# One product in and one out for a state-space layer: halves exchanged by transfers, the direct term by transposes

### What is the reference?

```python
# layer 0: attention and feed-forward, then, for x of 4 x 512 x 256, P = 64 complex states:
y_mod = _ln(y) * (1 + scale_a) + shift_a
Bu = einsum('bld,pd->blp', y_mod, B_bar)              # B_bar complex
xs = scan(x_t = Lam_bar * x_(t-1) + Bu_t)             # along l
a_y = 2.0 * einsum('blp,dp->bld', xs, C).real + D_diag * y_mod
y = y + gate_a * a_y
y_norm = _ln(y) * (1 + scale_c) + shift_c
y_mod = y_norm * (1 + scale_ff) + shift_ff
return y + gate_ff * (gelu(y_mod @ W1 + b1) @ W2 + b2)
```

### What does the change do?

The input is multiplied by one matrix only. ACT copies the product to SBUF, two transfers exchange its halves, and DVE multiplies by cosine and by the sine (whose table now carries the sign), adds, and scans; the state is exchanged in the same way and combined to one operand, which meets one output matrix. The direct term is the normalised input scaled on ACT by `DIRECT` and transposed by TensorE into the accumulating bank. The sum of the rotation moves from POOL to DVE, the bias of the output waits for the S5 input, and the S5 steps stand at other places of the frame. The transfers are issued by SyncE.

```diff
+                DIRECT[:, part] = DG * AB[:, 2, part]        # once, at the set-up; the sine table times sgn
# SyncE
+            def halves_swapped(to, of, done):
+                for h in range(2):
+                    sp.dma_start(to[NS * h:NS * (h + 1), :], of[NS * (1 - h):NS * (2 - h), :]).then_inc(done, 16)
+            def s5_swaps(j):
+                alone(sp, s5["bu_out"], j + 1)
+                halves_swapped(BU_SWAPPED, BU, s_bu)
+                alone(sp, s5["scan"], j + 1)
+                halves_swapped(STATE_SWAPPED, STATE, s_state)
# POOL
-                for i in range(2):
-                    g.tensor_tensor(WGF[:, i, :], WC[:, i, :], GATE_A[j], ALU.mult).then_inc(s5["wgf"], 1)
-                for k in range(KT):
-                    g.tensor_tensor(DGF[:, k, :], IDENT[:, :], DG[:, k, j], ALU.mult).then_inc(s5["wgf"], 1)
+                g.tensor_tensor(WGF, WC, GATE_A[j], ALU.mult).then_inc(s5["wgf"], 1)
...
-                output_bias(f, layer)
+                if not with_s5:
+                    output_bias(f, layer)
                 if with_next:
                     ln_rstd_pool(pool, norm_next(f, with_s5))
+                if with_s5:
+                    alone(pool, s5["xn_ready"], 2 * f)
+                    output_bias(f, layer)
...
-                if with_s5:
-                    alone(pool, s5["t2"], f)
-                    g.tensor_tensor(ROT, T1, T2, ALU.add).then_inc(s5["rot"], 1)
# ACT
                     if with_s5 and ft == 3:
-                        act.wait_ge(s5["wgf"], 4 * j + 4)
-                        a.activation(WG[:, 0, :, :], WGF[:, :, :], ACT.Copy).then_inc(s5["wg_hi"], 1)
-                        a.activation(DGP[:, 0, :, :], DGF[:, :, :], ACT.Copy).then_inc(s5["wg_hi"], 1)
-                    if with_s5 and ft == 5:
-                        for m in range(2):
-                            act.wait_ge(s5["cyf"], 2 * j + (m + 1))
-                            a.activation(CYP[:, m, 0, :], CYF[:, m, :], ACT.Copy).then_inc(s5["cy_hi"], 1)
+                        for k in range(KT):
+                            a.activation(XND[:, k, :], bank[T_BANK + k], ACT.Identity,
+                                         bias=DIRECT[:, 1, k, j], scale=DIRECT[:, 0, k, j]).then_inc(s5["xnd"], 1)
+                    if with_s5 and ft == 4:
+                        act.wait_ge(s5["bu_full"], j + 1)
+                        a.activation(BU, bank[S5_BANK], ACT.Copy).then_inc(s5["bu_out"], 1)
+                        act.wait_ge(s5["wgf"], j + 1)
+                        a.activation(WG[:, 0, :], WGF, ACT.Copy).then_inc(s5["wg_hi"], 1)
+                    if with_s5 and ft == 7:
+                        act.wait_ge(s5["cyx"], j + 1)
+                        a.activation(CYP[:, 0, :], CYX, ACT.Copy).then_inc(s5["cy_hi"], 1)
# DVE
                 if ft == 4:
-                    dve.wait_ge(s5["bu_full"], 2 * j + 1)
-                    v.tensor_tensor(T1, bank[S5_BANK], TAB_C, ALU.mult).then_inc(s5["t1"], 1)
-                    dve.wait_ge(s5["bu_full"], 2 * j + 2)
-                    v.tensor_tensor(T2, bank[S5_BANK + 1], TAB_S, ALU.mult).then_inc(s5["t2"], 1)
-                    dve.wait_ge(s5["wg_hi"], 2 * j + 2)
-                    lo_of(WG[:, 1, :, :], WGF[:, :, :], WG[:, 0, :, :]).then_inc(s5["wg_lo"], 1)
-                    lo_of(DGP[:, 1, :, :], DGF[:, :, :], DGP[:, 0, :, :]).then_inc(s5["wg_lo"], 1)
-                if ft == 5:
+                    dve.wait_ge(s5["bu_out"], j + 1)
+                    v.tensor_tensor(T1, BU, TAB_C, ALU.mult).then_inc(s5["t1"], 1)
+                    dve.wait_ge(s5["wg_hi"], j + 1)
+                    lo_of(WG[:, 1, :], WGF, WG[:, 0, :]).then_inc(s5["wg_lo"], 1)
+                    dve.wait_ge(s_bu, 32 * j + 32)
+                    v.tensor_tensor(T2, BU_SWAPPED, TAB_S, ALU.mult).then_inc(s5["t2"], 1)
+                    dve.wait_ge(s5["t2"], j + 1)
+                    v.tensor_tensor(ROT, T1, T2, ALU.add).then_inc(s5["rot"], 1)
                     dve.wait_ge(s5["rot"], j + 1)
                     v.tensor_tensor_scan(STATE, mag.to_broadcast([P, S]), ROT, 0.0, ALU.mult, ALU.add)\
                         .then_inc(s5["scan"], 1)
+                if ft == 5:
                     dve.wait_ge(s5["scan"], j + 1)
-                    v.tensor_tensor(CYF[:, 0, :], STATE, TAB_C, ALU.mult).then_inc(s5["cyf"], 1)
-                    v.tensor_tensor(CYF[:, 1, :], STATE, TAB_S, ALU.mult).then_inc(s5["cyf"], 1)
+                    v.tensor_tensor(CYC, STATE, TAB_C, ALU.mult).then_inc(s5["cyc"], 1)
                 if ft == 6:
-                    for m in range(2):
-                        dve.wait_ge(s5["cy_hi"], 2 * j + (m + 1))
-                        lo_of(CYP[:, m, 1, :], CYF[:, m, :], CYP[:, m, 0, :]).then_inc(s5["cy_lo"], 1)
+                    dve.wait_ge(s_state, 32 * j + 32)
+                    v.tensor_tensor(T1, STATE_SWAPPED, TAB_S, ALU.mult).then_inc(s5["cys"], 1)
+                    dve.wait_ge(s5["cys"], j + 1)
+                    v.tensor_tensor(CYX, CYC, T1, ALU.subtract).then_inc(s5["cyx"], 1)
+                if ft == 7:
+                    dve.wait_ge(s5["cy_hi"], j + 1)
+                    lo_of(CYP[:, 1, :], CYX, CYP[:, 0, :]).then_inc(s5["cy_lo"], 1)
# TensorE
-                for m in range(2):
-                    parts(bank[S5_BANK + m], [(WB[:, p, 2 * m + k, :], XN2[:, k, q, :]) for k in range(KT)])
+                parts(bank[S5_BANK], [(WB[:, p, k, :], XN2[:, k, q, :]) for k in range(KT)])
...
-                    parts(into[:, c0:c0 + D], [(CYP[:, m, p, at], WG[:, q, m, :]) for m in range(2)], stop=False)
                     for k in range(KT):
-                        op = parts(into[:, c0 + k * P:c0 + (k + 1) * P], [(XN2[:, k, p, at], DGP[:, q, k, :])],
-                                   start=False, stop=k == KT - 1)
+                        nc.tensor.matmul(into[:, c0 + k * P:c0 + (k + 1) * P], XND[:, k, at], IDENT[:, :],
+                                         start=tt % 2 == 0 and k == 0, stop=False, is_transpose=True)
+                pe.wait_ge(s5["wg_lo"], j + 1)
+                pe.wait_ge(s5["cy_lo"], j + 1)
+                for tt in range(TT):
+                    op = parts(into[:, c0:c0 + D], [(CYP[:, p, at], WG[:, q, :])], start=False)
...
                     if with_next and ft == 5:
+                        if with_s5:
+                            pe.wait_ge(s5["xnd"], 2 * f)
                         transpose_norm(norm_next(f, with_s5), ffn["t_full"])
```

More of the change, by code:

```diff
@@ L135, in cond_seq_kernel @@
 def cond_seq_kernel(nc, x, vecs, cond, wmod, bgate, wqkv, bv, wo, bo, w1_0, w2_0, b2_0,
-                    b_st, b_sw, c_st, c_sw, w1_1, w2_1, b2_1, out):
+                    b_st, b_sw, c_st, w1_1, w2_1, b2_1, out):
     ctx = ExitStack()
@@ L149, in cond_seq_kernel @@
         XN2 = sb("XN2", [P, KT, 2, S], F32R)
-        CYP = sb("CYP", [P, 2, 2, S], F32R)
+        CYP = sb("CYP", [P, 2, S], F32R)
         WQ = sb("WQ", [P, 3072], F32R)
@@ L169, in cond_seq_kernel @@
         DG = sb("DG", [P, KT, B])
+        DIRECT = sb("DIRECT", [P, 2, KT, B])
         STAT = sb("STAT", [P, TT, 6])
@@ L202, in cond_seq_kernel @@
         HF = PT[:, 2048:3072].rearrange("p (s t) -> p s t", s=2)
-        CYF = PT[:, 3072:4096].rearrange("p (m t) -> p m t", m=2)
+        CYC, CYX = PT[:, 3072:3584], PT[:, 3584:4096]
+        BU, BU_SWAPPED, STATE_SWAPPED = STATE, T2, T1
         TMP = PT[:, 3072:4096].rearrange("p (a t n) -> p a t n", a=2, t=2)
@@ L207, in cond_seq_kernel @@
         TAB_C, TAB_S = AO[:, 0:512], AO[:, 512:1024]
-        B_ST, B_SW, C_ST, C_SW = (AO[:, 1024 + 256 * i:1280 + 256 * i] for i in range(4))
+        B_ST, B_SW, C_ST = (AO[:, 1024 + 256 * i:1280 + 256 * i] for i in range(3))
         B2_0, B2_1, GB2 = (AO[:, 2048 + 256 * i:2304 + 256 * i] for i in range(3))
[L210 to L217, removed]
+        BB, WC, WGF, BBT = (AO[:, 3072 + 256 * i:3328 + 256 * i] for i in range(4))
+        XND = AO[:, 4096:5120].rearrange("p (k t) -> p k t", k=KT)
+        WB = WQ[:, 0:512].rearrange("p (s k n) -> p s k n", s=2, k=KT)
+        WG = WQ[:, 512:1024].rearrange("p (s n) -> p s n", s=2)
         PS = [ctx.enter_context(nc.psum_tensor(f"bank{i}", [P, 512], F32)) for i in range(4, 8)]
@@ L289, in cond_seq_kernel @@
         s5 = {n: sem(f"{n}_s5") for n in
-              ("t_full", "xnf", "xn_hi", "xn_ready", "bu_full", "t1", "t2", "rot", "scan", "cyf", "cy_hi", "cy_lo",
-               "wgf", "wg_hi", "wg_lo", "out_full", "out_free", "bb_t", "bbt", "wb_hi", "wb_lo")}
+              ("t_full", "xnf", "xnd", "xn_hi", "xn_ready", "bu_full", "bu_out", "t1", "t2", "rot", "scan", "cyc", "cys",
+               "cyx", "cy_hi", "cy_lo", "wgf", "wg_hi", "wg_lo", "out_full", "out_free", "bb_t", "bbt", "wb_hi", "wb_lo")}
+        s_bu, s_state = sem("bu_swapped"), sem("state_swapped")
         MT_FIRST = 4
@@ L483, in _ @@
             sp.dma_start(B2_1, b2_1.partition_broadcast(P)).then_inc(s_s5raw, 16)
```

(91 more changed lines are left out.)

### What does the profiler show before the change?

The page is one execution under the profiler, slowest core; times in us unless marked ns, Lnnn a source line. Parts: engine busy times, 40 slices in busy tenths (PEclk is TensorE's granted clock), DMA queues, the critical chain, the costliest instruction groups (busy, mean ns, idle before and its releaser), DMA issues.

```text
span 546.3 us, 9012 instructions
## 1 busy us (share of the span) xinstructions
PE 496.1 (91%) x3004; PEld 332.2 (61%) x3004; DVE 388.5 (71%) x615; ACT 290.7 (53%) x509; POOL 168.5 (31%) x355
## 2 busy tenths in 40 slices
PE   3677899899998999989988898899999979999996
PEld 3354444334533454334333797798988968898986
DVE  3288688978789867888874639869777997637443
ACT  2312567667576755777675545235444744253452
POOL 4135476301003100757810254223051253031200
PEclk9988899899999999999999899999999999999999
DMA  8946025332133432442010600000000000101011
GB/s 294 253 109 136 20 41 143 91 64 57 41 78 77 78 78 52 91 93 41 1 58 23 212 1 1 1 2 0 0 0 1 1 1 2 40 0 38 0 40 38
DMA packets 17248, 31.38 MB, mean 57 GB/s; under 512 B 1856, under 2 KB 7744, under 8 KB 16448
## 3 DMA queue, kind: packets, MB, share of 16 engines
q1 hardware_dynamic: 17216, 30.97, 22.5%
HBM read 11.83 MB, written 2.10 MB: 25 GB/s over the span
## 4 chain that ended last, share of the span: by engine, by line
PE 70%; DVE 14%; ACT 7%; issue 4%; DMA 2%; POOL 1%; SPq 0%; DVEq 0%; ACTq 0%; POOLq 0%
PE bank L1252 49%; PE banks L1252 16%; DVE STK L1076 3%; ACT PT L885 2%; DVE MX L1069 2%; PE banks L370 2%; DVE XN L378 1%; DVE STAT L345 1%; PE bank L1325 1%; DVE XH L363 1%; DMA PT<-in_wmod 1%; ACT STK L954 1%; ACT AO L920 1%; DMA STK<-STK 1%; DVE XN L376 1%
## 5 line engine op out<-in xcount | busy, mean ns | idle before, releaser
L1252 PE MATMUL bank<-STK 128*128 128x256 f32 (+1 forms) x1024 | 203.1, 329 | 10.9 <-ACT PT L885 8.6
L1252 PEld LDWEIGHTS bank<-STK 128*128 128x128 f32 (+1 forms) x1024 | 140.5, 190 | 87.9 <-ACT PT L885 64.4
L1069 DVE TENSOR_REDUCE MX<-banks 128x2 f32<-128x1024 f32 x128 | 154.7, 1221 | 21.6 <-PE banks L1252 20.8
L885 ACT ACTIVATE PT<-bank 128x512 f32<-128x512 f32 x256 | 139.1, 597 | 55.2 <-PE bank L1252 53.5
L1076 DVE TENSOR_TENSOR STK<-PT,STK 128x512 fp32r<-128x512 f32 (+1 forms) x68 | 57.6, 851 | 63.0 <-ACT STK L954 62.8
L1252 PE MATMUL banks<-XN,STK 128*128 128x512 f32 x384 | 101.5, 403 | 0.7 <-ACT STK L954 0.4
L1252 PE MATMUL banks<-STK 64*128 64x512 f32 x256 | 96.8, 472 | 1.8 <-DMA STK<-STK 1.4
L947 ACT ACTIVATE PT<-banks,VEC_SB 128x512 f32<-128x512 f32 x64 | 44.1, 689 | 98.4 <-PE banks L1252 95.7
L1252 PEld LDWEIGHTS banks<-XN,STK 128*128 128x128 f32 x384 | 68.7, 190 | 17.1 <-ACT STK L954 3.9
L1252 PE MATMUL bank<-PT,AO 128*32 128x512 f32 x512 | 68.8, 610 | 0.0
L355 POOL TENSOR_SCALAR VE<-MV 128x4 f32<-128x4 f32 x16 | 7.5, 468 | 148.9 <-DVE MV L349 148.9
(11 more groups left out here) (123 smaller groups left out, 509.5 us busy)
## 6 DMA issues: line engine op xcount, KB each, us to landing
STK<-STK SPq DMA_DIRECT2D x64, 256.0 KB, 4.2
PT<-in_wmod SPq DMA_DIRECT2D x1, 2560.0 KB, 12.4
X<-in_x SPq DMA_DIRECT2D x4, 512.0 KB, 13.3
WRAW<-in_w SPq DMA_DIRECT2D x2, 1024.0 KB, 6.5
PT<-in_w SPq DMA_DIRECT2D x2, 1024.0 KB, 8.2
out_y<-X SPq DMA_DIRECT2D x8, 256.0 KB, 2.2
WRAW<-in_wqkv SPq DMA_DIRECT2D x1, 768.0 KB, 6.9
PT<-in_wmod SPq DMA_DIRECT2D x1, 512.0 KB, 5.7
```

The source lines that it names most:

```text
L885: a.activation(PTV[:, kt, j, :], bank[4 + j % 2], ACT.Exp, scale=SCALE).then_inc(exp_done, 1)
L1069: v.reduce_max(MX[:, (s // 4) % 2, :, (s // 2) % 2, 2 * (s % 2) + half], PS1[:, 2 * half:2 * half + 2, :], AX_X).then_inc(s1_free, 1)
L1252: return nc.tensor.matmul(out_, lhsT, rhs, start=start, stop=stop, skip_group_check=True)
```

### How fast was the old version?

| what | value |
|---|---|
| median of three runs | 549.27 us |
| the profiled execution, its time / its span | 549.06 / 546.3 us |
| granted clock of TensorE, mean | 0.984 |
| busy share: TensorE, DVE, ACT, GpSimd (POOL) | 91%, 71%, 53%, 31% |
| chain that ended last: TensorE, DVE, ACT, issue, DMA | 70%, 14%, 7%, 4%, 2% |
| starts of the four scans (L1178), 1.216 us each | 352.3, 385.5, 418.7, 456.7 us |
| a DVE pass of 512 columns (L1169, L1171, L1181, L1182) | 0.69 us |
| rotation's sum on POOL (L824) | 1.62 us |
| low parts of the gated weights on DVE, both instructions | 2.12 us |
| low part, one of the two, of the state's product (L1076) | 0.68 us |
| ACT copy of 512 columns (L971) | 0.63 us |

### What happened to the run time?

The edit saved 3.6% of the run time.

The kernel after takes 528.94 us (median of four runs, 527.13 to 533.12) against 549.17 us for the kernel before: ratio 0.9644, 95% interval 0.9592 to 0.9697, so 20.2 us or 3.6% faster. The profiled execution took 527.13 us, its span is 525.3 us.

The account below looks back on a forecast made before the run. TensorE was taken to set the pace, but not throughout, with DVE's work and ordered waits limiting the gain. Frames one and two at 3.5 to 4 us each, three nothing, four 2.5, set-up 0.5: some 10.5 us, so 538.8 us, range 531.5 to 547.

Parts of the forecast that it names:

- 2.5 in the fourth: Fourth feed-forward frame carrying the state-space layer: forecast to get 2.5 us shorter.
- The size of the removed work: TensorE, each S5 frame: inputs -1.38, state products -1.43, direct products -2.66, eight transposes +0.87, so 4.6 us less.
- Frame three gives nothing: Third S5 frame: no gain, with TensorE read as busy 30.96 of 34 us and DVE 30.38.
- 3.5 to 4 us each: First two S5 frames: gain of each, as 25 us of DVE work plus waits meet a 28.6 us frame.
- The price of the exchange: DVE waits in order for ACT's copy (0.6 us) and a transfer (2.2 to 4.2 us), mostly hidden in frames one and two.
- strongest way to a slower kernel: All four frames: each exchange costs DVE 5 us without slack, its ordered waits bind, 555 us; slower had chance 0.08.
- 7 to 8 us of chain against 10 us: From input product to low part 5: copy, transfer, two passes and scan, against about 10 us of other TensorE work.
- DVE's sum: DVE work per frame: low parts -1.7 and -0.6 us, rotation's sum +0.69, one 512-column pass +0.69: about 0.9 less.
- The smaller set-up of the coefficients: Outside the four S5 frames: a shorter set-up of the coefficients gives half a microsecond.

### Why was the prediction wrong?

**What was forecast.** 538.8 us, with 531.5 to 547 as the range, from a gain of 10.5 us: 3.5 to 4 us in each of the first two frames that carry the state-space layer (S5), nothing in the third, 2.5 in the fourth, half a microsecond outside. The kernel after took 528.9 us, a gain of 20.2. The four frames gave 7.06, 4.96, 4.04 and 1.99 us. So the forecast missed some 4.5 us in the first two frames and 4.0 in the third, and was 0.5 too high in the fourth; the remaining 1.6 lie outside.

**Main cause.** In these four frames TensorE sets the pace and loses 4.59 us of products in each: the S5 input goes from 2.75 to 1.36 us and the S5 output from 5.50 to 2.30. By themselves these 18.4 us are worth only 8.4 us in the four frames (the kernel before with nothing but fewer products took 537.6 us), because other engines then hold TensorE up. The change removes these holds in the first three frames: with the bias on POOL moved away from the normalisation, ACT's copies of the state's product moved behind the last Gelu, and the rotation's sum on DVE, the kernel before with fewer products took 528.4 us and its four frames 122.62 us. The kernel after takes 528.9 us and 122.67 us. So these four pieces are enough for the gain in the frames. The two kernels are not the same in all else: the one put together exchanges nothing, and its DVE has the larger low parts of the weights; leaving the exchange out of the kernel after took 1.8 us off its frames, and what the smaller low parts are worth was not measured by itself.

**The size of the removed work was right.** 4.6 us a frame was forecast, 4.59 measured in frame 2; and with as much work given back to TensorE in the kernel after, frames 1 and 2 grew by 4.57 and 4.54 us.

**"Frame three gives nothing" failed by the boundary of a stretch.** It rested on a stretch of 34 us, 412 to 446 us, with TensorE busy for 30.96. The third frame ends at 432.83 us, and in it TensorE was busy 33.05 of 33.08 us; the idle 3 us belonged to the start of the fourth. The third frame gave 4.04 us. The fourth gave 1.99 us, for 2.5 forecast.

**"3.5 to 4 us each" in frames one and two failed by what was left out.** They gave 7.06 and 4.96 us. The forecast named the bias's move nowhere. Before, POOL's pass of 2.4 us met DVE at the start of the frame and TensorE waited three times in the first frame, 2.86 us together; after, once, 0.74 us. These 2.12 us and the 4.59 of the products make 6.7 of the 7.06. With the bias alone put back into the kernel after, the four frames took 7.55 us more (532.8 us in all). The move of the bias alone, in the kernel before, gave 3.25 us. The new place of ACT's copies was not priced either: it was worth 6.65 us in the four frames once the products and the bias were out of the way (537.1 to 529.7 us).

**The price of the exchange was too high.** The forecast let DVE's ordered waits for copy and transfer eat about 1 us of each of the first two frames, and its strongest way to a slower kernel was 5 us for each. A transfer took 2.3 us from issue to landing, and with the exchange left out (the cross terms missing) frames 1 and 2 changed by 0.02 and 0.01 us, frames 3 and 4 by 0.82 and 0.92; 527.2 us in all. The forecast also reckoned 7 to 8 us of chain against 10 us of TensorE's queued work, which hides the exchange altogether; frames 1 and 2 bear that out, and the 1 us taken off for it contradicts this.

**DVE's sum came out, and did not matter.** It was forecast to shrink by 0.9 us a frame, and it did on the average: 115.47 to 111.82 us over the four. In the second frame it grew, from 25.57 to 26.39 us, because the bias now lengthens a normalisation from 1.38 to 3.47 us. At 93% busy (26.39 of 28.28) DVE still made TensorE wait for nothing in that frame.

**What is left.** Some 2 us of the 20.2 lie outside the four frames. The smaller set-up of the coefficients, for which half a microsecond was forecast, lies in the frame ahead of them, which went from 26.59 to 26.33 us. The rest lies ahead of that frame, which begins at 303.33 us before and at 300.70 after. Three kernels with the very same code up to there (the kernel after, the one with the bias put back and the one with TensorE's work put back) begin it at 300.70, 298.88 and 303.60 us. So this part of the difference is not shown to belong to the change.

### What carries over to other kernels?

Where one engine sets the pace, price the work that is taken off it, and then ask which wait becomes the next one. Here two holds (waits of 2.0 and 1.2 us of TensorE for another engine) lay behind each other: removing the first alone moved the kernel from 537.6 to 537.1 us, and removing both to 529.7. The second alone was not removed in any run. A pass on POOL belongs where the DVE work beside it has slack, and an engine that works in order should not stand before a late operand with an early one behind it. Cut the stretches of a profile at the frames of the program, or idle time is put down to the wrong one.

### What did the runs show of the hardware?

A DVE pass can be held for the whole of a POOL pass. A DVE pass of the normalisation takes 400 ns at the least and up to 2,502 in the kernel after, which is about the length of POOL's bias pass (2.58 us); the low part of 0.69 us took 2.86 in the kernel before, beside a bias pass of 2.42. The Trainium skill, in "SBUF — State Buffer", section "Who interferes with whom", says that a DVE pass in a two-port mode, or one with two inputs in SBUF beside a POOL pass that reads SBUF, is blocked until the other ends; the trace agrees for the low part, which has two inputs in SBUF (2.86 us). The normalisation's pass, with one tensor as input, was held as well (2.50 us); that it ran in a two-port mode is shown by no run here.

A long hold cost more than its length. In the kernel after TensorE waited 3.50 us in frame 4, and then ran for a few microseconds at a lower clock. The windows, with the granted clock in the third column from the right; 0.58 of full speed, which lies between the levels of 1.2 and 2.4 GHz, so mostly at the lower:

```profile
422.00:424.00 2.00, 1.37 (x11) 1.40 (x12) 2.00 (x6) 1.26 (x2) 0.00 (x0) 0.99 0.00 0
424.00:428.00 4.00, 4.00 (x17) 3.59 (x16) 3.93 (x13) 1.55 (x2) 1.67 (x2) 0.58 0.00 0
428.00:432.00 4.00, 4.00 (x25) 3.53 (x24) 3.32 (x4) 3.57 (x6) 3.67 (x3) 1.00 0.03 6
```

The eight transposes in it took 1.91 us where they take 1.04, and the up product 2.36 us for 1.63. The kernel after with TensorE's old work put back had no such hold there (its longest wait in frame 4 was 0.68 us, its clock 1.00), and its frame 4 was the shorter one, 34.47 us against 35.82. In the kernel before the waits there were 0.77 and 2.27 us and the clock stayed at 1.00. In the kernel before with fewer products alone the wait was 3.96 us, the granted clock 0.50 for 8 us behind it (429.7 to 438 us), and the down step there took 2.90 us for 1.66. So the waits and the clock took back in that frame what the products gave, and 1.37 us more.
